# Softmax of a pair of units: one maximum and one difference over two score banks

## What was changed

The two score banks become one PSUM tensor of 128 x 2 x 512. VectorE waits for both, takes one maximum over both banks and one difference over both; the one semaphore `s_free` counts pairs, and both exponentials and both banks' next scores wait for it. The scheduler's estimates, and so the items' order on each engine, stay as they are.

```diff
-D_FIRST_STEPS, D_A_STEPS, P_A_STEPS = 48, 76, 24
+D_FIRST_STEPS, D_A_STEPS, P_A_STEPS = 40, 56, 24
...
+        Sp = ctx.enter_context(nc.psum_tensor("psS", [P, 2, 512], F32))
+        Sb = [Sp[:, i, :] for i in range(2)]
...
-        s_full, s_free = pair("s_full"), pair("s_free")
+        s_full, s_free = pair("s_full"), sem("s_free")
...
                 for i in range(2):
-                    pe.wait_ge(s_free.sem(n + i), s_free.reuse(hs, n + i))
+                    pe.wait_ge(s_free, hs + n // 2 + 1)
...
             def exponentials(hs, n):
-                act.wait_ge(s_free.sem(n), s_free.did(hs, n))
+                act.wait_ge(s_free, hs + n // 2 + 2)
                 act_fn(PR[:, n % 4, :], PR[:, n % 4, :], ACT.Exp).then_inc(exp_done.sem(n), 1)
...
             def less_maxima_of_pair(hs, n, turned, ht, ns):
 
-                before = steps[1]
-                scores = [Sb[i][:].rearrange("p (s k) -> p s k", s=ns) for i in range(2)]
-                maxima = [MX[:, (n + i) % 4, 0:ns] for i in range(2)]
+                scores = Sp[:].rearrange("p i (s k) -> p i s k", s=ns)
+                maxima = MX[:, n % 4:n % 4 + 2, 0:ns]
                 for i in range(2):
                     dve.wait_ge(s_full.sem(n + i), s_full.did(hs, n + i))
-                    V.tensor_reduce(maxima[i], scores[i], AX, ALU.max).then_inc(dstep, 1)
-                    steps[1] += 1
-                for i in range(2):
-                    dve.wait_ge(dstep, steps[0] + before + i + 1)
-                    for u in turned[i]:
-                        dve.wait_ge(t_full.sem(u), t_full.did(ht, u))
-                    V.tensor_tensor(PR[:, (n + i) % 4, :].rearrange("p (s k) -> p s k", s=ns), scores[i],
-                                    maxima[i].unsqueeze(2).broadcast_to([P, ns, 512 // ns]), ALU.subtract)\
-                        .then_inc(s_free.sem(n + i), 1)
+                V.tensor_reduce(maxima, scores, AX, ALU.max).then_inc(dstep, 1)
+                steps[1] += 1
+                dve.wait_ge(dstep, steps[0] + steps[1])
+                for u in latest(*turned[0], *turned[1]):
+                    dve.wait_ge(t_full.sem(u), t_full.did(ht, u))
+                V.tensor_tensor(PR[:, n % 4:n % 4 + 2, :].rearrange("p i (s k) -> p i s k", s=ns), scores,
+                                maxima.unsqueeze(3).broadcast_to([P, 2, ns, 512 // ns]), ALU.subtract).then_inc(s_free, 1)
```

More of the change, by code:

```diff
@@ L448, in pair @@
             return Pair(ctx, nc, name)
-        Tb, Mb, Sb, Ob = ([ctx.enter_context(nc.psum_tensor(f"ps{n}{i}", [P, 512], F32)) for i in range(2)]
-                          for n in "TMSO")
+        Tb, Mb, Ob = ([ctx.enter_context(nc.psum_tensor(f"ps{n}{i}", [P, 512], F32)) for i in range(2)]
+                      for n in "TMO")
+        Sp = ctx.enter_context(nc.psum_tensor("psS", [P, 2, 512], F32))
+        Sb = [Sp[:, i, :] for i in range(2)]
         t_full, t_free = pair("t_full"), pair("t_free")
         m_full, m_free = pair("m_full"), pair("m_free")
-        s_full, s_free = pair("s_full"), pair("s_free")
+        s_full, s_free = pair("s_full"), sem("s_free")
         o_free = pair("o_free")
@@ L1348, in _ @@
             V = nc.vector
-            for events in (m_free, s_free, o_free, ss_done, rope_done):
+            dve.sem_inc(s_free, 1)
+            for events in (m_free, o_free, ss_done, rope_done):
                 events.begin(dve)
```

## The computation

```python
# layer 0, l = 0, 1: 8 heads of 64, windows of 64 queries that see 128 keys
sim = jnp.einsum('bhwid,bhwjd->bhwij', bq, bk)
sim = jnp.where(mask, -jnp.finfo(sim.dtype).max, sim)
attn = jax.nn.softmax(sim, axis=-1)
out = jnp.einsum('bhwij,bhwjd->bhwid', attn, bv)
# layer 1: 16 heads of 8, 256 tokens, causal
scores = jnp.einsum('bhqd,bhkd->bhqk', q, k)
scores = jnp.where(causal, scores, -jnp.inf)
attn = jax.nn.softmax(scores / np.sqrt(DK), axis=-1)
ctx = jnp.einsum('bhqk,bhkd->bhqd', attn, v)
```

## Where the time went without the edit

| | |
|---|---|
| time, median of 3 | 912.31 us (911.45 to 915.12) |
| profiled execution: its own time, its span | 914.29 us, 912.0 us |
| TensorE busy (granted clock 0.93 on average) | 708.9 us, 78% |
| VectorE busy, instructions | 634.9 us, 70%, 1521 |
| ScalarE busy | 506.3 us, 56% |
| GpSimd busy | 392.6 us, 43% |
| maxima (L1372) on VectorE, 160 | 102.7 us |
| differences (L1378) on VectorE, 160 | 102.3 us |
| exponentials (`PR` from `PR`) on ScalarE, 160 | 95.0 us |

### Profiler output for the unedited kernel

The page is one execution under the profiler, slowest core; times in us unless marked ns, Lnnn a source line. Parts: engine busy times, 40 slices in busy tenths (PEclk is TensorE's granted clock), DMA queues, the critical chain, the costliest instruction groups (busy, mean ns, idle before and its releaser), DMA issues.

```text
span 912.0 us, 20686 instructions
## 1 busy us (share of the span) xinstructions
PE 708.9 (78%) x7337; PEld 530.3 (58%) x7351; DVE 634.9 (70%) x1521; ACT 506.3 (56%) x901; POOL 392.6 (43%) x470
## 2 busy tenths in 40 slices
PE   3688786689899874998998769875996689698830
PEld 1455564457576643675766447762775567598830
DVE  5686775597878674978686759647675599276645
ACT  2444654375676743665767456554666375587711
POOL 7452632560534053506240544019201537368880
PEclk9899998799999997998999979999998699899975
DMA  6700000000000000000000000000000355222104
GB/s 181 205 1 1 1 1 1 1 1 3 1 2 3 2 1 3 1 2 1 1 2 1 1 1 2 2 1 1 2 1 1 110 151 178 63 71 70 62 37 145
DMA packets 43839, 30.03 MB, mean 33 GB/s; under 512 B 7650, under 2 KB 41692, under 8 KB 43484
## 3 DMA queue, kind: packets, MB, share of 16 engines
q1 hardware_dynamic: 39932, 23.17, 8.7%
q0 software_dynamic: 2560, 5.25, 1.5%
q10 hardware_dynamic: 1248, 0.28, 0.2%
HBM read 18.98 MB, written 9.44 MB: 31 GB/s over the span
## 4 chain that ended last, share of the span: by engine, by line
PE 42%; DVE 21%; POOL 14%; issue 12%; ACT 8%; DMA 1%; DVEq 0%; POOLq 0%; ACTq 0%; SPq 0%
PE psM L793 18%; ACT arena L1160 5%; PE psO L878 5%; PE psT L836 4%; PE psS L863 4%; POOL arena L1844 3%; POOL arena L1847 3%; DVE arena L1490 3%; DVE PR L1378 3%; PE psS L827 3%; POOL yt_scratch L1870 3%; POOL RS L1823 2%; ACT L1160 2%; PE psO L793 2%; DVE arena L1477 2%
## 5 line engine op out<-in xcount | busy, mean ns | idle before, releaser
L793 PE MATMUL psM<-arena 128*128 128x128 f32 (+7 forms) x1168 | 269.3, 374 | 52.5 <-DVE arena L1490 33.5
L793 PEld LDWEIGHTS psM<-arena 128*128 128x128 f32 (+5 forms) x1168 | 157.7, 192 | 107.6 <-DVE arena L1490 47.4
L1160 ACT ACTIVATE arena<-psT 128x512 f32<-128x512 f32 (+3 forms) x296 | 149.6, 530 | 124.4 <-PE psT L836 40.6
L1160 ACT ACTIVATE arena<-psM 128x512 f32<-128x512 f32 (+2 forms) x168 | 88.5, 542 | 124.0 <-PE psM L793 122.9
L1822 POOL TENSOR_SCALAR RS<-MV 128x2 f32<-128x2 f32 x56 | 13.0, 232 | 289.5 <-DVE MV L1526 201.6
L1372 DVE TENSOR_REDUCE MX<-psS 128x4 f32<-128x512 f32 (+1 forms) x160 | 102.7, 683 | 42.7 <-PE psS L863 23.1
L1844 POOL TENSOR_TENSOR arena<-arena,powm 128x8 f32<-128x8 f32 x64 | 111.1, 1736 | 5.3
L1160 ACT ACTIVATE PR<-PR 128x512 f32<-128x512 f32 x160 | 95.0, 626 | 17.6 <-DVE PR L1378 17.3
L1378 DVE TENSOR_TENSOR PR<-psS,MX 128x512 f32<-128x512 f32 x160 | 102.3, 680 | 0.0
L836 PE MATMUL psT<-ident,PR 128*128 128x128 f32 x640 | 92.7, 280 | 12.2 <-ACT PR L1160 8.5
L836 PEld LDWEIGHTS psT<-ident,PR 128*128 128x128 f32 x640 | 72.3, 143 | 37.0 <-issue 24.1
(11 more groups left out here) (198 smaller groups left out, 1161.8 us busy)
## 6 DMA issues: line engine op xcount, KB each, us to landing
arena<-in_L_ffn_w SPq DMA_DIRECT2D x50, 128.0 KB, 2.4
xg_scratch<-zeros SPq DMA_DIRECT2D x12, 256.0 KB, 3.9
arena<-xg_scratch SPq DMA_DIRECT2D x12, 256.0 KB, 2.7
arena<-yt_scratch SPq DMA_DIRECT2D x4, 512.0 KB, 5.3
arena<-in_L_ffn_wqkv SPq DMA_DIRECT2D x2, 768.0 KB, 4.7
arena<-in_L_ffn_ln_g SPq DMA_DIRECT2D x1, 1024.0 KB, 6.6
arena<-in_L_ffn_ln_b SPq DMA_DIRECT2D x1, 1024.0 KB, 9.3
out<-arena SPq DMA_DIRECT2D x4, 256.0 KB, 2.2
```

Of the source, the lines that this page charges most:

```text
L793: return nc.tensor.matmul(o, lhsT, rhs, start=start, stop=stop)
L1160: return nc.scalar.activation(o, i, f, **kw)
```

## A guess before measuring

The prediction saw no single engine as the bound, but a chain of hand-overs between VectorE, ScalarE and TensorE. It summed 912.3 - 2.4 (VectorE saving) + 4 (ScalarE's late start) to about 914 us, range 907 to 922.

## Measured

New time over old: 1.0090, so slower.

| | before | after |
|---|---|---|
| time, median of 15 runs each | 916.34 us (910.62 to 919.08) | 924.04 us (918.21 to 928.33) |
| ratio, 95% interval | | 1.0090 (1.0063 to 1.0118), about 8.2 us slower |
| profiled execution: own time, span | 914.29, 912.0 us | 918.80, 916.9 us |
| VectorE busy, instructions | 634.9 us, 1521 | 633.0 us, 1361 |

The account below looks back on a forecast made before the run.

Parts of the forecast that it names:

- Durations of the merged operations: VectorE's maximum and difference over both banks: each 1,024-column operation should last 0.68 + 0.52 = 1.20 us.
- What VectorE saves: VectorE's maximum and difference: 2.36 us a pair instead of 2.39, so 0.03 saved, 2.4 us over 80 pairs.
- What ScalarE's late start costs: ScalarE's exponentials start 0.56 us later behind the whole difference; cap 11.8 us, a third taken as reaching the end, 4 us.
- Scores of the first bank later: TensorE's next scores for the first bank start later, those for the second no later: under 1 us.
- The rival: ScalarE's waits all on the chain, low-slack pairs joining: 912.3 + 11.8 = about 924 us; slower by over 0.5% had chance 0.32.

Follow-up runs that it names:

- The gap alone: Kernel before, two maxima and two differences kept; only the first difference now waits for the second maximum: 921.12 us, ratio 1.0065.
- late start alone: Kernel before, but VectorE waits for both score banks to be full before the first of its two maxima: 916.04 us, ratio 1.0025.
- late start and gap: Kernel before, two maxima and two differences kept; first maximum waits for both full banks, first difference for both maxima: 924.30 us, ratio 1.0113.

## Afterwards

### Why the prediction was wrong

The change made the kernel 0.9% slower, ratio 1.0090 (1.0063 to 1.0118), about 8.2 us; 914 us and no change that matters had been forecast, with 907 to 922 as the range, and the median came to 924.04 us. Some 4 us of the distance are not the change's: the forecast started from 912.31 us, the median of three runs, and fifteen runs of the same kernel gave 916.34.

**The main cause** is a longer chain on VectorE at the two joints of each pair (from the scores to the maximum, and from the maximum to the difference), not longer work in it. Before, the first maximum has one wait ahead of it, for the first score bank, and the first difference needs only the first maximum, which is done 0.6 us before the second ends. After, the maximum has two waits ahead of it, one for each bank, and the difference needs the instruction directly ahead of it. Put into the kernel before by two changed waits, with two maxima and two differences and nothing merged, the two joints gave 1.0113 (1.0093 to 1.0133), a slowdown no smaller than the change's. The wait for the preceding maximum alone gave 1.0065 (1.0039 to 1.0091), the wait for both banks alone 1.0025 (1.0010 to 1.0040). Scaled to the change's smaller gap, 0.119 us a pair against 0.153 in that run, the sum is 6.0 × 0.119 / 0.153 + 2.3 = 7.0 us, within the change's interval of 5.8 to 10.8 us.

Point by point:

- *Durations of the merged operations*: 1.20 us expected for 1,024 columns, 1.221 and 1.225 measured. That is close, but the 0.02 us on each add up to 0.046 a pair, more than the 0.03 that the pair was to save. Maxima and differences together keep VectorE busy for 195.6 us where it was 198.3.
- *What VectorE saves*: a dependent successor was put at 0.04 us behind the end of the maximum, as the multiply stands behind the reciprocal in the trace of before, giving 2.36 us a pair and 2.4 us saved in all. **This is the step that failed.** The maximum takes 1.221 us and the difference starts 1.320 us after its start, so 0.10 us behind its end in the mean: 0.03 at 48 of the 80 pairs, but 0.12 at 4 and 0.19 to 0.22 at 28. One row at a favourable place had been taken for all. The pair takes VectorE 2.467 us where 2.36 had been forecast, 0.06 of the difference from this hand-over and 0.05 from the durations; against the 2.401 of before, 0.066 a pair is lost and not 0.03 saved, 5.3 us over 80 pairs. With the first difference of the kernel before made to wait for the second maximum, that joint alone cost 6.0 us.
- *The start of the maximum* was not in the sum at all. Where VectorE sits waiting for the scores (some 45 of 80 pairs), the first maximum started 0.041 us behind the last score matmul, the merged one 0.148 us. That joint alone cost 2.3 us. It is not half of the input that is waited for: the two banks are full within 0.01 us of each other at most pairs, so the trace points to the second wait itself as what takes the 0.1 us.
- *What ScalarE's late start costs*: the size of the delay was near (the first exponential 0.56 us later by forecast; 0.77 later at the pair measured, 0.17 of it because the gap there was 0.21 and not 0.04 us), and ScalarE's waits for the difference did grow, from 17.3 to 43.1 us. But 4 us of it were expected at the end, and with this delay alone, 38.8 us of such waits, the kernel took 1.0000 (0.9983 to 1.0017) of the time. A term of 4 us was nothing that can be measured, to within 1.6 us either way; these 4 us too many hid part of what the VectorE term had too few.
- *Scores of the first bank later, under 1 us*: right; alone it gave 0.9981 (0.9959 to 1.0002).
- *The rival*, about 924 us if all of ScalarE's waits lay on the chain, comes near the measured time by luck, with the wrong mechanism: by itself that wait costs nothing.

What stays open: how much of the gap reaches the end. The gap alone passed on half of its 12.2 us. The change with two maxima put back, which has no late start but a gap of 0.180 us a pair, gave 1.0112 (1.0079 to 1.0146), 7.2 to 13.3 us; 6.0 × 0.180 / 0.153 = 7.1 us is at the edge of that. And if VectorE's whole time per pair is what counts, the change's 0.066 us would give only 6.0 × 0.066 / 0.161 + 2.3 = 4.8 us. So a smaller further cost of the merged difference, with the late exponentials and banks beside the gap, is not ruled out; but with one maximum and two differences, where the first exponential and the first bank are early again, the kernel took 924.08 us, 1.0098 (1.0066 to 1.0130), and won nothing back. Nor is it shown how much came by way of TensorE's clock: the runs of the late start alone had a mean granted clock of 0.922, those of late start and gap 0.920, and the runs of the kernel before beside them 0.926. The clock is not behind the change as a whole, as its profiled execution was 4.9 us longer than that of before at a higher mean clock (0.935 against 0.930).

### What to carry to other kernels

Two half operations in a row hide each other's joints: the second half of the maximum covers the wait of the first difference, and the first half has one wait ahead of it where the merged one has two. Before merging, price the joints (when the first instruction may start, how far behind its predecessor's end a dependent one starts, over all places and not one row) as carefully as the instructions; here VectorE had 160 instructions and 1.9 us of busy time less, and the kernel became 8.2 us slower. When busy times of groups are added up, overlaps count twice: the sum of the two groups fell by 9.3 us here, the time they really took by 2.7. A wait that grows on an engine with slack can be worth nothing: put in alone, 21.5 us more of ScalarE's waits cost no time. Test such a wait alone before it is believed.

### What the runs showed of the hardware

On VectorE an independent successor starts ahead of its predecessor's end: two 512-column operations of 0.68 us start 0.60 apart. One that waits for the predecessor by semaphore starts 0.03 to 0.22 us behind its end, most when waits for other engines stand behind that wait in the queue. In the change it is 0.03 us at the 48 pairs where the difference itself carries the wait for the maximum, 0.12 at 4 where one instruction that only waits stands between the two by the trace, and 0.19 to 0.22 at 28 where two do. The Trainium skill, "Perfetto Trace Analysis", section "DVE / Act Engine Instruction", has the next instruction begin its prefetch when the engine has finished executing, and the semaphore pushed only when the written bytes are acknowledged; the trace agrees, with 0.08 us ahead of the end without a dependence. The Trainium skill, "VectorE: DVE Perf Modes", section "The DRAIN you can't avoid", finds that a semaphore after each of a row of copies costs nothing extra; here a wait for the directly preceding instruction, in place of the one before it, cost 0.153 us a pair, and the measurement decides.

A single instruction reads two PSUM banks at no extra cost that shows: 1.225 us for 1,024 columns over two banks, 0.68 for 512 in one, so 0.54 for 512 more. The Trainium skill, "VectorE: DVE Perf Modes", section "The TRN2 errata", has (N + 151) / 0.96 ns for a tensor-tensor operation in fp32, which by estimate is 1,224 ns for 1,024 columns; the trace agrees to a nanosecond.

The time of one kernel varies by a percent, and longer runs go with a lower clock granted to TensorE: the kernel after took 918.21 us at a mean granted clock of 0.939 and 928.33 us at 0.916.
